# Projection weights given transposed and split in place, GpSimd's fills ahead of the first root, and the halves of x loaded in turn

### What is the reference?

```python
qkv = einsum('bsh,oh->bso', layernorm(x), Wqkv) + bqkv      # Wqkv (768, 256)
attn = softmax(where(causal, -inf, q @ k.T * 16 ** -0.5))
o = einsum('bsh,oh->bso', attn @ v, Wout) + bout            # Wout (256, 256)
x = x + layernorm(o)
h = layernorm(x)
top, ids = top_k(h @ router_w.T, 1)                         # router_w (8, 256)
xs = h * sigmoid(top)
routed = sum(where(ids == e, (silu(xs @ wg_e) * (xs @ wu_e)) @ wd_e, 0) for e in range(8))
shared = (silu(h @ sg) * (h @ su)) @ sd
x = x + layernorm(routed + shared)
```

### What does the change do?

The host lays out Wqkv, Wout and the router weights transposed, and the bias by partitions, so that the DMAs bring them in the form in which they are used. The five units W0 to W2, WO and RW go. ScalarE rounds the loaded weights to the high parts; VectorE subtracts, from SBUF, into the place of the raw weights. Two parts (q and k columns) are done ahead of the units of x, the columns of v after the first X units, Wout and router ahead of SQ00. GpSimd's fills (`sel`, `mask`, `ident_b`, `k_rows`, `v_sb`) stand ahead of the first root, and its selects wait for the first normalisation. The second half of x is requested when the first has landed.

```diff
+        wqkvT_raw = at("wqkvT_raw", [P, KC, 3 * D], F32, 154 * KB)   # place of wT_lo
+        woutT_raw = at("woutT_raw", [P, KC, D], F32, 138 * KB)       # place of woT_lo
...
-        first_units = [(f"W{i}", "AD") for i in range(3)] + [("WO", "AD"), ("RW", "AD")]
-        first_units += x_units[0] + qk_units(0, range(4)) + v_units(0) + x_units[1] + op_units(0, (0, 1))
+        first_units = x_units[0] + qk_units(0, range(4)) + v_units(0) + x_units[1] + op_units(0, (0, 1))
...
+        def qkv_parts(w):
+            return w[:, 0, 0:2 * D], w[:, 1, 0:2 * D], w[:, :, 2 * D:3 * D]
...
         def _(sp):
             for b in range(NB):
+                if b:
+                    sp.wait_ge(x_loaded[b - 1], 16)
                 sp.dma_start(x_sb[:, TB * b:TB * b + TB, :], x[b].rearrange("(t p) d -> p t d", p=P)) \
...
-            rstd_of(slice(0, TB))
             pool.iota(left_sb, [[-P, NT]], base=NT * P, channel_multiplier=-1,
...
             step(pool.memset(v_sb[:, :, :, 16:32], 1.0))
+            rstd_of(slice(0, TB))
             pool.wait_ge(pool_step, steps)
+            pool.wait_ge(norm_ready, TB)
...
         def _(act):
+            act.dma_start(wqkvT_raw[:, :, :], Wqkv.rearrange("(k p) n -> p k n", p=P)).then_inc(w_loaded, 16)
+            act.dma_start(bqk[:, :], bass.AP(tensor=bqkv.tensor, offset=0, ap=[[4, P], [1, 4]])).then_inc(bias_loaded, 16)
             act.dma_start(bv_bc[:, :], row_broadcast(bqkv, 2 * D, D)).then_inc(bias_loaded, 16)
+            act.dma_start(rwT_raw[:, :, :], router_w.rearrange("p (k e) -> p k e", k=KC)).then_inc(w_rest_loaded, 16)
+            act.dma_start(woutT_raw[:, :, :], Wout.rearrange("(k p) n -> p k n", p=P)).then_inc(w_rest_loaded, 16)
+            def weight_hi(hi, raw):
+                act.activation(hi, raw, ACT.Copy).then_inc(w_hi, 1)
...
+            act.wait_ge(w_loaded, 16)
+            for hi, raw in zip(qkv_parts(wT_hi), qkv_parts(wqkvT_raw)):
+                weight_hi(hi, raw)
+            act.wait_ge(bias_loaded, 32)
...
                 if name == "SQ00":
+                    act.wait_ge(w_rest_loaded, 32)
+                    weight_hi(woT_hi[:, :, :], woutT_raw[:, :, :])
+                    weight_hi(rwT[:, :, 0, :], rwT_raw[:, :, :])
...
+            def weight_lo(n, lo, raw, hi):
+                dve.wait_ge(w_hi, n + 1)
+                dve.tensor_tensor(lo, raw, hi.bitcast(F32), ALU.subtract).then_inc(w_lo, 1)
             first_norm(0)
...
+            dve.wait_ge(w_loaded, 16)
+            for n in range(2):
+                weight_lo(n, *qkv_lo[n])
+            dve.wait_ge(bias_loaded, 32)
...
                 if name == "SQ00":
+                    dve.wait_ge(w_rest_loaded, 32)
+                    weight_lo(3, woT_lo[:, :, :], woutT_raw[:, :, :], woT_hi[:, :, :])
+                    weight_lo(4, rwT[:, :, 1, :], rwT_raw[:, :, :], rwT[:, :, 0, :])
                     dve.wait_ge(consts_ready, 3)
                 prepare(name)
                 if name == f"X0{KC - 1}":
+                    weight_lo(2, *qkv_lo[2])
                     first_norm(1)
```

More of the change, by code:

```diff
@@ L129, in build_block @@
         wgu_sb = at("wgu_sb", [P, E * KC * F2], F32, 140 * KB)
-        wqkv_raw = at("wqkv_raw", [P, 6, D], F32, 140 * KB)
-        wout_raw = at("wout_raw", [P, 2, D], F32, 146 * KB)
+        wqkvT_raw = at("wqkvT_raw", [P, KC, 3 * D], F32, 154 * KB)
+        woutT_raw = at("woutT_raw", [P, KC, D], F32, 138 * KB)
         wT_hi = at("wT_hi", [P, KC, 3 * D], F32R, 148 * KB)
@@ L139, in build_block @@
         bv_bc = at("bv_bc", [P, D], F32, 185 * KB)
-        rw_sb = at("rw_sb", [P, D], F32, 186 * KB)
-        bqk_raw = at("bqk_raw", [P, P], F32, 187 * KB)
+        rwT_raw = at("rwT_raw", [P, KC, E], F32, 186 * KB)
         small = [204 * KB]
@@ L210, in build_block @@
         w_loaded = sem("w_loaded")
+        w_rest_loaded = sem("w_rest_loaded")
+        w_hi = sem("w_hi")
+        w_lo = sem("w_lo")
         bias_loaded = sem("bias_loaded")
@@ L378, in _ @@
             sp.wait_ge(x_loaded[1], 16)
-            sp.wait_ge(w_loaded, 64)
+            sp.wait_ge(w_loaded, 16)
             sp.wait_ge(zero_ready, 1)
@@ L605, in prepare @@
                     prep_unit(name, k_op[b][0][:, i, :], bank, bias=k_ones[:, 0:1], scale=k_rows[:, 0:1])
-            for name, _ in first_units[5:]:
+            for name, _ in first_units:
                 if name == "SQ00":
+                    act.wait_ge(w_rest_loaded, 32)
+                    weight_hi(woT_hi[:, :, :], woutT_raw[:, :, :])
+                    weight_hi(rwT[:, :, 0, :], rwT_raw[:, :, :])
                     act.wait_ge(consts_ready, 3)
@@ L818, in first_norm @@
                     norm_apply(tok_sb, x_sb, t).then_inc(norm_ready, 1)
+            def weight_lo(n, lo, raw, hi):
+                dve.wait_ge(w_hi, n + 1)
+                dve.tensor_tensor(lo, raw, hi.bitcast(F32), ALU.subtract).then_inc(w_lo, 1)
             first_norm(0)
[L821 to L830, removed]
+            qkv_lo = list(zip(qkv_parts(wT_lo), qkv_parts(wqkvT_raw), qkv_parts(wT_hi)))
+            dve.wait_ge(w_loaded, 16)
+            for n in range(2):
+                weight_lo(n, *qkv_lo[n])
+            dve.wait_ge(bias_loaded, 32)
             def prepare(name):
@@ L1197, in _ @@
             pe.wait_ge(consts_ready, 1)
[L1198 to L1214, removed]
             def hl(hi, lo, *index):
@@ L1231, in prepare @@
                     bank = enter_prep(name)
+                    pe.wait_ge(w_lo, 2)
                     pe.wait_ge(prep_dve, prep.emptied(f"X{b}1", "D"))
@@ L1237, in prepare @@
                     bank = enter_prep(name)
+                    pe.wait_ge(w_lo, 3)
                     pe.wait_ge(prep_dve, prep.emptied(f"X{b}1", "D"))
@@ L1350, in out_projection @@
                     bank = enter_post(f"OP{b}{i}")
+                    pe.wait_ge(w_lo, 4)
                     pe.wait_ge(post_dve, post.emptied(f"A{b}1", "D"))
@@ L1360, in router @@
                 bank = enter_post(f"R{b}")
+                pe.wait_ge(w_lo, 5)
                 pe.wait_ge(post_dve, post.emptied(f"X{b}1", "D"))
@@ L1548, with router_layout, bias_layout @@
     arrays, args = {}, []
+    def router_layout(a):
+        return a.T.reshape(2, P, -1).transpose(1, 0, 2).reshape(P, -1)
+    def bias_layout(a):
+        return np.concatenate([a[:512].reshape(4, P).T.reshape(-1), a[512:]])
+    layouts = {"L0_attn_Wqkv": np.transpose, "L0_attn_Wout": np.transpose,
+               "L0_ffn_router_w": router_layout, "L0_attn_bqkv": bias_layout}
     for name in INPUTS:
-        a = np.ascontiguousarray(inputs[name])
+        a = np.asarray(inputs[name])
+        a = np.ascontiguousarray(layouts[name](a) if name in layouts else a)
         arrays[name] = a
```

### Where does the old version spend its time?

The page is one execution under the profiler, slowest core; times in us unless marked ns, Lnnn a source line. Parts: engine busy times, 40 slices in busy tenths (PEclk is TensorE's granted clock), DMA queues, the critical chain, the costliest instruction groups (busy, mean ns, idle before and its releaser), DMA issues.

```text
span 301.9 us, 4628 instructions
## 1 busy us (share of the span) xinstructions
PE 256.9 (85%) x1545; PEld 196.1 (65%) x1545; DVE 205.8 (68%) x421; ACT 159.8 (53%) x236; POOL 105.3 (35%) x157
## 2 busy tenths in 40 slices
PE   0669899987999999998889799945879999999940
PEld 0559667654665665674678697844758888888830
DVE  2885766786666775568657828633649999999840
ACT  1313488877565565778461554461645757475400
POOL 1920000001322232335411100724626767676762
PEclk9959999999999999999799989995999999999996
DMA  7899991000744728000196300456213323232100
GB/s 244 185 83 134 134 259 44 4 3 1 257 143 167 279 48 323 3 2 0 12 350 198 115 25 2 171 108 211 103 53 92 109 70 117 66 104 70 53 25 0
DMA packets 20095, 32.97 MB, mean 109 GB/s; under 512 B 1880, under 2 KB 12904, under 8 KB 20072
## 3 DMA queue, kind: packets, MB, share of 16 engines
q1 hardware_dynamic: 17104, 27.28, 34.2%
q0 software_dynamic: 1744, 4.20, 4.5%
q10 hardware_dynamic: 1224, 1.19, 1.2%
HBM read 22.43 MB, written 11.02 MB: 111 GB/s over the span
## 4 chain that ended last, share of the span: by engine, by line
PE 54%; DVE 18%; POOL 9%; DMA 6%; issue 6%; ACT 5%; DVEq 0%; ACTq 0%; POOLq 0%
PE ps L1176 45%; PE ps L1318 5%; POOL rstd L473 4%; POOL xs_dram L547 2%; DVE row_sb L802 2%; DMA xs_dram<-row_sb,pos_u 2%; DVE wsl_lo L1143 2%; DMA row_sb<-L_attn_x 2%; DMA ysh_dram<-ysh_sb,pos_u 1%; DVE stats L792 1%; PE ps L1328 1%; DVE h_sb L1106 1%; PE ps L1345 1%; POOL out L565 1%; ACT pT L619 1%
## 5 line engine op out<-in xcount | busy, mean ns | idle before, releaser
L876 DVE TENSOR_REDUCE rmax<-ps 128x1 f32<-128x512 f32 (+3 forms) x88 | 54.1, 638 | 20.5 <-PE ps L1176 18.5
L519 POOL TENSOR_SCALAR_AFFINE_SELECT pT<-pT 128x512 f32<-128x512 f32 (+1 forms) x40 | 22.0, 552 | 104.5 <-ACT pT L619 104.5
L619 ACT ACTIVATE pT<-ps 128x1024 f32<-128x1024 f32 x40 | 40.7, 1026 | 26.5 <-PE ps L1176 26.5
L1143 DVE TENSOR_TENSOR wsl_lo<-wgu_sb,wsl_hi 128x1024 fp32r<-128x1024 f32 x30 | 37.9, 1270 | 2.6 <-ACT wsl_hi L742 2.6
L473 POOL TENSOR_TENSOR rstd<-var_e,mhalf 128x1 f32<-128x1 f32 (+1 forms) x21 | 26.7, 1271 | 34.6 <-DVE var_e L798 26.6
L646 ACT ACTIVATE silu_sb<-ps 128x512 f32<-128x512 f32 x23 | 13.7, 597 | 43.3 <-PE ps L1176 43.3
L1176 PE MATMUL ps<-wsl_hi,xinT_hi 128*128 128x512 f32 x60 | 28.0, 467 | 4.1 <-DVE xinT_lo L1136 3.2
L742 ACT ACTIVATE wsl_hi<-wgu_sb 128x1024 fp32r x30 | 30.3, 1065 | 1.5 <-issue 1.5
L1176 PE MATMUL ps<-wdn_sb,rhT 128*128 x120 | 28.4, 380 | 0.9 <-ACT rhT L646 0.9
L1176 PEld LDWEIGHTS ps<-wdn_sb,rhT 128*128 128x128 f32 x120 | 22.6, 189 | 4.7 <-issue 1.2
L1318 PE MATMUL ps<-pT,v_sb 128*32 128x512 f32 (+3 forms) x256 | 22.0, 441 | 2.7 <-POOL pT L519 2.3
(11 more groups left out here) (174 smaller groups left out, 610.7 us busy)
## 6 DMA issues: line engine op xcount, KB each, us to landing
wgu_sb<-L_ffn_w_gate_up SPq DMA_DIRECT2D x8, 1024.0 KB, 6.1
wdn_sb<-L_ffn_w_down SPq DMA_DIRECT2D x8, 512.0 KB, 7.7
xs_dram<-zero_sb SPq DMA_DIRECT2D x1, 3847.5 KB, 33.8
xin<-xs_dram SPq DMA_DIRECT2D x15, 256.5 KB, 2.8
ysh_dram<-zero_sb SPq DMA_DIRECT2D x1, 1920.0 KB, 38.2
ysh_in<-ysh_dram SPq DMA_DIRECT2D x15, 128.0 KB, 2.2
row_sb<-L_attn_x SPq DMA_DIRECT2D x2, 512.0 KB, 6.4
sgu_raw<-L_ffn_shared_gate_up SPq DMA_DIRECT2D x1, 1024.0 KB, 5.0
```

What stands on the lines that cost most here:

```text
L519: pool.affine_select(out=view, in_=view, compare_op=ALU.is_ge, fill=0.0, base=0, pattern=pattern, channel_multiplier=-1).then_inc(causal_d ...
L619: act.activation(pT[:, u, :], st_ps[n % 2].rearrange("p i c -> p (i c)"), ACT.Exp, scale=SCALE) \
L876: dve.tensor_reduce(rmax[:, g % 2, c:c + 4 * (len(heads) - 1) + 1:4], m_ps[n % 2][:, 0:w * len(heads)].rearrange("p (h c) -> p h c", c=w), ...
L1143: dve.tensor_tensor(wsl_lo[s % 2][:, :, cols], owned_half(e, half), wsl_hi[s % 2][:, :, cols].bitcast(F32), ALU.subtract).then_inc(wsl_lo_ ...
```

### How long did it take before?

| what | value |
|---|---|
| median of three timed runs | 303.22 us (303.15 to 304.83) |
| the profiled execution's own span | 301.9 us |
| PE busy | 256.9 us, 85% |
| DVE busy | 205.8 us, 68% |
| ACT busy | 159.8 us, 53% |
| POOL busy | 105.3 us, 35% |

### What was predicted before the run?

TensorE was taken to bound the kernel, waiting on other engines until its first projections at 17.67 us; 3.8 + 1.2 + 0.5 = 5.5 us sooner, late splits and rotation about even, gave 297.7 us, 8 in 10 between 295.6 and 300.0.

### Faster or slower?

Run time went down by 1.4%.

The changed kernel takes 298.87 us (median of four runs, 297.74 to 300.13), against 303.47 for the kernel before in the same comparison: a ratio of 0.9857 with a 95% interval of 0.9818 to 0.9896, or 3.2 to 5.5 us less. The profiled execution took 297.87 us. A ratio is estimated from the runs in the faster of two states that executions fall into, so that it is not quite the ratio of the medians, and it leaves out two of the ten runs with only the fills moved.

What follows compares the result with a forecast made beforehand.

Steps and rivals of the forecast that it cites:

- The main cause: Before the first projection: with the fills ahead of the root, the first half's four normalisations run alone, 5.22 - 1.38 = 3.8 us saved.
- the half of x that now loads without the other lands perhaps 0.5 us sooner: At the load of x: its first half, loading alone, lands perhaps 0.5 us sooner, an estimate from its 4.73 us.
- 1.2 us is saved: VectorE before the projections: two subtractions (1.2 us) instead of 2.5 us of low parts stand ahead of those of x.
- the late splits and the PSUM rotation: Before the first placement of q: late Wout and router splits cost some 0.8 us; fewer PSUM rotation units give about that back.
- The sum: At the first projection: 3.8 + 1.2 + 0.5 = 5.5 us saved, so the start comes near 12.2 instead of 17.67.
- The strongest way to the other side: Contention only moves to statistics and new subtractions: another 3.8 us lost, 1.5 to late bias or landing; near 303.0, not faster.

### Why the prediction held, and which of its steps did not

The time (298.87 us) lies in the range of 295.6 to 300.0 and 1.2 us above the predicted 297.7. The main cause was forecast; of the smaller terms, two failed and one, called even, was mis-sized.

**The main cause: GpSimd's fills no longer stop VectorE.** Before, the four normalisations of the first half of x ran beside two fills of 1.79 us and took 5.22 us, one instruction alone 4.05; with the fills ahead of the root they take 1.38. The forecast was 3.8 us for this term, and it is 3.8. With the fills put back behind the root and the rest of the change kept, the normalisations took 5.02 us, the projections began at 18.57 instead of 14.99, and the kernel was no faster than before (ratio 0.9999, 0.9966 to 1.0031). With the fills moved and nothing else changed the ratio was 0.9911 (0.9867 to 0.9955), and the projections began only 2.15 us sooner (15.52), because the weights' transposes then ended the wait. The rest of the change so lets the term come out whole; what it adds in time is not resolved, as this interval overlaps that of the whole change (0.9818 to 0.9896). The Trainium skill, "SBUF — State Buffer", section "SBUF: two separate sides", says that VectorE, in some modes, and GpSimd take one pair of ports as an exclusive lock, so that the other "fully blocks". For the fills the trace agrees: the instructions were not all slowed a little, one of them stood for 4053 ns against a median of 414. But it stood through five GpSimd instructions in a row, and not for one. Beside GpSimd's selects no such stop is seen: there the other three normalisations took 571, 415 and 415 ns. So the stop, and that it goes with the fills, is shown; that this lock makes it is not.

**Failed: "the half of x that now loads without the other lands perhaps 0.5 us sooner".** It landed 1.27 us later, at 6.79. The step took the two halves for rivals; with the wait between them taken out, the first half landed at 6.78 again. The rival is the weights' queue. Between 3 and 4 us the two queues moved 73 and 75 packets, but those of the transposed weights are rows of 768 floats (3 KB) where the old ones were 256 (1 KB), so x had 0.07 MB in that microsecond instead of 0.15. With the same weights loaded in 1 KB packets x landed at 5.38 and the projections began at 13.57. The Trainium skill, "DMA: Bandwidth & Descriptors", section "Queues, rings and completion order", says that each DMA engine goes round the queues that have work at packet granularity. The equal counts agree with that.

**Failed: "1.2 us is saved" because fewer subtractions stand ahead of those of x.** From the last normalisation to the first projection it was 3.71 us before (13.96 to 17.67) and is 3.59 after (11.40 to 14.99): 0.12 us saved. VectorE does have less to do, but it is no longer what ends this wait; the path goes through TensorE's transposes of x (1.96 us), ScalarE's high part (0.61) and VectorE's low part (0.70). The transposes themselves, which took 1.09 us before, now take 1.94, because TensorE has not run at all ahead of them: the weights' transposes that were removed had kept it busy until shortly before. With sixteen idle transposes in their place those of x took 1.09 us again, and 0.65 us of the way from landing to the first projection was saved, though the projections ended no sooner (25.86 against 25.91).

**Mis-sized: the late splits and the PSUM rotation, called even, were worth 0.74 us.** The forecast set 0.8 us of cost for the splits against as much from fewer units in the rotation. From the end of the first projections to the `qk_hi` that later stands on the chain it is 13.60 us in the kernel before (28.79 to 42.39) and in the one with only the fills moved, and 12.86 to 12.89 in the changed kernel and in the four made from it (fills put back, weights in 1 KB packets, halves of x at once, TensorE kept busy). The chains of waits, before and then after:

```profile
28.79 0.45 PE ps L1228 x4
...
42.39 0.70 ACT qk_hi L580
```

```profile
25.91 0.87 PE ps L1223 x8
...
38.77 0.70 ACT qk_hi L591
```

Before, the V units (projections of v) of the second half waited for a bank that VectorE still emptied; after, they wait for nothing but their data. The PE timelines, before and then after, show it at the first of these matmuls:

```profile
32.52 0.36 PE L1176 MATMUL ps<-wT_hi,tT_hi 128*128 128x256 f32 x1 [1.02 <-DVE k_odd L856]
```

```profile
28.46 0.34 PE L1189 MATMUL ps<-wT_hi,tT_hi 128*128 128x256 f32 x1
```

The splits of Wout and the router (0.63 and 0.21 us on ScalarE) stand ahead of the first placement of q as forecast, and in the chain of the changed kernel they do not appear. At the first V matmul the gain is 1.18 us (3.73 to 2.55 behind the first projections), of which 0.44 is given back up to the `qk_hi`. That the bank makes it is read from the wait; no run changed it alone.

**The sum.** 3.83 from the normalisations, 0.12 behind them, less 1.27 for x: 2.68 us at the first projection, where 5.5 was forecast: the start came at 14.99 and not near 12.2. With 0.20 from shorter projections and 0.74 from the rotation it is 3.62 us at that `qk_hi` (42.39 to 38.77), inside the measured 3.2 to 5.5. The 0.20 is hardly a gain of the change: with the same matmuls the projections took 9.95 to 11.27 us in the kernels made from it. The profiled executions differ by 5.8 us at the end; the 2.2 us beyond 3.62 arise in the later stages, and as runs of one kernel spread over 3.5 us (the kernel before took 300.24 to 303.77 in 19 runs), they are not put down to the change. That the time came so near the forecast is in part luck: by the start the forecast was 2.8 us too hopeful, and 3.62 us off the 303.22 that it started from give 299.6, close to the upper bound of 300.0. The kernel before was also at the slow end of its spread in that comparison (303.47); against its later median of 302.00 the changed kernel's 298.87 is 3.1 us less.

**The strongest way to the other side did not come.** It was that the contention only moves: fills slow the statistics, and selects slow the new subtractions. The fills, moved up, end at 5.90 us, before x lands, and where x lands at 5.38 (weights in 1 KB packets), while the second fill still runs, the four statistics take 1.42 us as always. The two subtractions from SBUF take 1.29 us beside the selects; it is the selects that are held up. Six of them took 1.80 us in the kernel with only the fills moved (beside subtractions from PSUM) and 2.64 in the changed one, where a single one stands for 1.19 us instead of 0.34 and ends 0.2 us after the second subtraction. Nothing waits for them.

### What carries over to other kernels?

When an elementwise instruction on VectorE shows a maximum of ten times its median, look at what GpSimd runs in that stretch, and put its fills where VectorE waits for a load. Changing the layout of one load changes the packet size, and so the share that another queue gets while both run: read the packets of each queue in the first microseconds, and keep those of the load that is not on the path small. Work taken off an engine shortens the path only down to the next chain beside it, so follow that chain before the difference is booked.

### What did the runs show of the hardware?

- A VectorE normalisation in SBUF stood 4.05 us through two GpSimd fills of 1.79 us and three short ones, twice (4053 ns in the kernel before, 4055 with the fills put back); beside GpSimd's selects, 0.35 to 0.39 us each, three took 571, 415 and 415 ns, and alone they take 0.41 us.
- Two queues in flight moved equal numbers of packets, not of bytes: 75 of 3 KB against 73 of 1 KB in one microsecond, 77.9% of the DMA engines' time against 21.9%.
- Eight transposes took 1.94 us on a TensorE that had not run, and 1.09, at a granted clock of 1.00, after others that ended 1.2 us earlier (10.50 to 11.69). After a further wait of 1.80 us the granted clock was 0.50, and the first projections took 0.63 us each, later ones 0.39. In the changed kernel the first projections took the same 0.63, while its granted clock reads 1.00 there; by the durations, that reading does not tell the clock of the start.
- VectorE's subtractions of two SBUF operands held up one of GpSimd's selects (1.19 us instead of 0.34; all six 2.64 instead of 1.80) and were not held up themselves (0.68 us each, as with one operand in PSUM).
